# Attention: four unread products of 512 columns on TensorE in front of each wait for the added rows

## The edit

Each `turn` first waits until the accumulator `pa` is free, then makes four products of 512 columns from the keys of its group, all into the whole of `pa`, and then waits for the added rows. Nothing reads the products: the four transposes write over them. The wait for `pa` stood behind the wait for the rows before. There are 16 turns, so 64 products.

```diff
             def turn(G, t):
+                after(pe, s_qa, nth(G, t))
+                for _ in range(4):
+
+                    pe.matmul(pa[:].rearrange("p h n -> p (h n)"), ka[0:96, G, 0:P], ka[0:96, G, :], start=True, stop=True)
                 pe.wait_ge(s_seq, PER * G + LINKS * (OT - t))
-
-                after(pe, s_qa, nth(G, t))
                 for h in range(GROUP):
                     ins = pe.transpose(pa[:, h, :], added[:, t, h, :], identf)
                 ins.then_inc(s_pa, 1)
```

## What the kernel has to compute

```python
x = x + 0.5 * ffn(layernorm(x))          # NF4 weights, LoRA, relu; 1024 -> 2752 -> 1024
x = x + attn(layernorm(x))               # 32 heads of 32, 8 key/value heads, 512 tokens
x = x + 0.5 * ffn(layernorm(x))

# in attn, after rope:
scores = einsum('bhqd,bhkd->bhqk', q, k) / sqrt(32)
chunk_max = max of the causal scores over chunks of 16 keys
topk_idx = top_k(chunk_max, 8)
allowed = causal & (key in a top chunk | key < 128 | key > query - 128)
out = softmax(where(allowed, scores, NEG)) @ v @ wo.T
```

## Baseline

| | |
|---|---|
| measured, median of 3 | 729.8 us (729.71 to 733.32) |
| the profiled execution: its own time, and its span on the slowest core | 726.65 us, 724.9 us |
| TensorE, VectorE, ScalarE, GpSimd busy | 85%, 71%, 58%, 13% of the span |
| mean granted TensorE clock of that core | 0.900 |
| transposes of the added rows (L1530) | 64, from 414.9 us to 526.3 us |
| idle before them until VectorE's `added` (L1453) | 8.5 us, 6 times |
| second layer's products of 512 columns (L927) | 264, busy 62.4 us |
| values (L1559), idle before until VectorE's `o` (L1464) | 8.9 us |

### One profiled run, no edit

One profiled execution on the slowest core, in us unless ns is written; L12 is line 12 of the kernel. 1 busy time (PEld: TensorE's weight loads), 2 busy tenths in 40 slices (PEclk: granted clock), 3 DMA queues, 4 the chain that ended last, 5 costly groups with the idle time before them and its releaser, 6 DMA issues. The chain is left out here.

```text
span 724.9 us, 8668 instructions; the slowest of 8 cores (718.0 to 724.9 us)
## 1 busy us (share of the span) xinstructions
PE 616.2 (85%) x3312; PEld 480.7 (66%) x3312; DVE 511.4 (71%) x867; ACT 423.4 (58%) x435; POOL 96.3 (13%) x88
## 2 busy tenths in 40 slices
PE   1597999999999999806896399989879589999998
PEld 1375777777788788605675265545447489998886
DVE  5989999999959997135369587786725656554542
ACT  5689998999699995014488444444442134443431
POOL 0000000000000000035454133334340000000000
PEclk9998999999999999956899558777899789999999
DMA  8943545454786544175300301010007045445541
GB/s 251 324 146 145 199 149 188 161 203 152 219 272 195 197 177 183 50 233 167 100 12 11 116 7 53 11 50 30 30 1 212 25 156 169 163 159 178 189 156 58
DMA packets 31561, 99.57 MB, mean 137 GB/s; under 512 B 4224, under 2 KB 5376, under 8 KB 31168
## 3 DMA queue, kind: packets, MB, share of 16 engines
q1 hardware_dynamic: 31136, 98.50, 40.7%
q0 software_dynamic: 384, 0.52, 0.3%
HBM read 72.79 MB, written 26.21 MB: 137 GB/s over the span
## 5 line engine op out<-in xcount | busy, mean ns | idle before, releaser
L319 ACT ACTIVATE f_wf<-f_wf 128x2048 f32<-128x2048 f32 (+1 forms) x144 | 244.6, 1764 | 13.1 <-DVE f_wf L435 12.1
L569 PE MATMUL f_ps<-f_xt,f_hilo 128*128 128x512 f32 x528 | 126.3, 396 | 4.2 <-DVE f_hilo L458 4.2
L600 PE MATMUL f_ps<-f_hilo,f_ht 128*128 128x512 f32 x528 | 120.9, 389 | 1.3 <-DVE f_hilo L458 1.3
L569 PEld LDWEIGHTS f_ps<-f_xt,f_hilo 128*128 128x128 f32 x528 | 100.8, 191 | 28.4 <-DVE f_hilo L458 4.6
L600 PEld LDWEIGHTS f_ps<-f_hilo,f_ht 128*128 128x128 f32 x528 | 99.0, 188 | 22.8 <-DVE f_hilo L458 1.7
L762 DVE TENSOR_TENSOR f_hilo<-f_wf,f_hilo 128x1024 fp32r<-128x1024 f32 x44 | 53.9, 1225 | 40.1 <-ACT f_hilo L851 40.0
L851 ACT ACTIVATE f_hilo<-f_wf 128x1024 fp32r<-128x1024 f32 x44 | 46.4, 1054 | 38.1 <-PE f_ps L927 31.7
L902 PE MATMUL f_ps<-f_xt,f_hilo 128*128 128x256 f32 x528 | 66.8, 283 | 0.0
L902 PEld LDWEIGHTS f_ps<-f_xt,f_hilo 128*128 128x128 f32 x528 | 64.8, 192 | 0.1
L1393 ACT ACTIVATE at_prob<-at_pst 128x512 f32<-128x512 f32 (+1 forms) x64 | 34.1, 543 | 52.5 <-PE at_pst L1547 37.4
L927 PE MATMUL f_ps<-f_hilo,f_ht 128*128 128x512 f32 x264 | 62.4, 395 | 0.0
(11 more groups left out here) (170 smaller groups left out, 822.5 us busy)
## 6 DMA issues: line engine op xcount, KB each, us to landing
f_wf<-codes SPq DMA_DIRECT2D x44, 512.0 KB, 5.1
weights<-f_wf SPq DMA_DIRECT2D x44, 512.0 KB, 2.7
f_wf<-weights SPq DMA_DIRECT2D x44, 512.0 KB, 3.7
qk_wnat<-w_qkv SPq DMA_DIRECT2D x12, 512.0 KB, 5.1
at_wnat<-w_o SPq DMA_DIRECT2D x8, 512.0 KB, 3.4
f_under_h<-x SPq DMA_DIRECT2D x4, 512.0 KB, 9.8
f_under_x<-x SPq DMA_DIRECT2D x1, 2048.0 KB, 13.4
x<-f_under_x SPq DMA_DIRECT2D x8, 256.0 KB, 3.2
```

Source lines behind the costliest of these rows:

```text
L319: act.activation(chunk(i), chunk(i), ACT.Prelu, scale=scale, bias=bias, alpha=alpha).then_inc(s_chain, 1)
L569: pe.matmul(out, w[wi][:, k, :], xt[:, xi, k, :], start=(k == 0 and wi == 0 and xi == 0), stop=False)
L600: ins = pe.matmul(out, ht[:, hi, j, t * P:(t + 1) * P], w[wi][:, jj, :], start=(j == 0 and hi == 0 and wi == 0), stop=False)
```

## On the chip

The kernel needs nearly the same time, 0.48% more.

| | before | after |
|---|---|---|
| measured, median | 730.52 us (19 runs) | 734.48 us (19 runs) |
| ratio | | 1.0048, 95% interval 1.0028 to 1.0068 |
| profiled execution, spans of the eight cores | 718.0 to 724.9 us | 720.1 to 733.3 us |
| mean granted clock of a core, median of the eight | 0.903 | 0.923 |
| attention at low clock, first score to last division, median core | 70.0 us | 47.2 us |

The kernel is slower by half a per cent, although in the traced executions a third of the time at low clock is gone. In some executions of every kernel here the cores of a die run longer at a lower clock; the medians in the first row are over all 19, while the ratios in this document compare executions without that. The last two rows are differences of start times (first L1519, first and last L1462) in the trace, taken on each core.

The account below looks back on a forecast made before the run. TensorE and VectorE were taken to bound the attention in turn, VectorE later at full clock. 729.8 - 4.9 (clock held) + 4.8 (early sets) - 2.5 (earlier rise) = 727.2 us, taken as 727.5 us, range 721 to 734 us.

Parts of the forecast that it names:

- cost nothing there: In a full-clock turn, the products ahead of both tiles' transposes fill TensorE's idle time, 1.9 us against 1.87 us, at no cost.
- 1.6 us was assumed: Four products at half clock on TensorE, about 1.7 times the 0.95 us they cost at full clock.
- it holds more often and gives 4.9 us back in the turns: Clock held throughout the turns returns 2.5 us in one, about 0.9 us in an earlier, perhaps 1.5 us in a later.
- 1.3 us of idle time: TensorE idle time left in a full-clock turn once the products fill the gap, instead of 3.2 us.
- The start: From 424 to 440 us, TensorE full at half clock: three sets cost 4.8 us, an earlier clock rise returns about 2.5 us.
- The strongest way to the other side: The 1.35 us gap before the values still lowers the clock; sets cost 4.8 us early, some 1.5 us later: 736 us.

## Afterwards

### Why the prediction was wrong

The prediction was 727.5 us, faster by 0.4%; the kernel took 734.48 us against 730.52 us, slower by 0.48%. A turn below is the time from one division to the next; a full-clock turn has next to none of it at a granted clock of 0.50.

- **The step that failed: in a full-clock turn the products "cost nothing there", because they only fill TensorE's idle time.** Full-clock turns were 15.4 us before and are 16.1 and 16.8 us after. The main cause of the slower time is the products ahead of tile 0's transposes. With them alone the kernel took 1.0104 times the time before (1.0059 to 1.0149), and the median core needed 101.7 us from first to last division in two traced executions, as with the whole change (101.8 us) and against 95.9 us before. With tile 1's alone it needed 95.0 us in one traced execution and 98.2 us in another. Tile 1's products, ahead of the wait with the idle time, are not free either: with them alone the first full-clock turn stayed at 15.4 us, later ones took 16.2 us, because TensorE came to the values 0.86 us after VectorE had divided instead of 0.12 us.
- **What they delay lies off TensorE.** In a full-clock turn ScalarE copies the turned rows of tile 0 and only behind that makes the high half of an older output; GpSimd waits for it and then runs a 2.4 us weight split. The copy waits for the four products, so the split starts 13.5 us instead of 12.45 us after the division, and GpSimd now holds up two small VectorE operations for 2.70 us instead of one for 2.09 us. VectorE's chain sets the turn: it grows by 0.6 us. With the high half made ahead of that copy, the first full-clock turn fell from 16.1 to 15.6 us. The operation that writes the penalties into the added rows took 2.42 us beside the split and 0.22 us without it. The Trainium skill, page "SBUF — State Buffer", section "SBUF: two separate sides", says that VectorE and GpSimd share a pair of ports that one of them takes as a whole for its instruction, so that a VectorE operation with two inputs in SBUF is blocked by a GpSimd operation that reads SBUF until that one ends. The trace agrees: that VectorE operation has two such inputs, and its 2.42 us are the length of the split (2.38 us).
- **Low-clock turns became longer at the same clock.** In turns with 10 us or more of low clock TensorE has no idle time ahead of the added rows, only 1.35 to 1.81 us ahead of the values, and four products cost 1.87 us (1.6 us was assumed, and counted only in the early stretch). With 17.1 us of low clock a turn takes 20.2 us against 18.1 us before (up to 18.7 us with products ahead of the first group's turns alone), with 13.7 us 18.5 to 18.7 us against 17.6 us. With tile 1's products alone the turn with 13.7 us stays at 17.6 us, with tile 0's alone it is 18.3 to 18.6 us.
- **The clock: it was forecast that it holds more often and gives 4.9 us back in the turns.** It did hold more often: low clock between first score and last division fell from 70.0 to 47.2 us on the median core. But where 1.3 us of idle time was forecast to be left around such a wait, 2.36 us were: 0.55 us ahead of the added rows and 1.81 us ahead of the values, which started at 464.18 us. The second had been 1.35 us before with the transposes ahead of it at half clock (1.11 us); at full clock they take 0.66 us and leave more. The clock was at 0.57 in the window behind that gap, so full and low turns still follow each other. What the shorter low stretches gave back was less than the longer turns cost: the sum of the turns rose by 5.9 us where 4.9 us less was forecast. The Trainium skill tells of this under "TensorE: Matmul & The Clock Gate", section "HAM oscillation — how this bites in real kernels": a wait that comes round in each pass of a loop sends the clock down each time; its case waits 3 to 5 us for a DMA. The trace agrees that the fall comes back behind a recurring wait, with 0.57 and 0.67 at two such gaps; here they are waits of 1.81 us for VectorE.
- **The start was right in its mechanism and wrong in its sign.** A net loss of 2.3 us was forecast there, three sets at half clock less what an earlier rise returns. On the slowest core the clock rose at 416 us and stayed up, so of the six sets ahead of the first division only one ran at half clock (2.05 us) and five at full clock (1.09 to 1.20 us each, not 1.6 us), and the stretch became 2.5 us shorter (43.5 to 41.0 us). With the first two sets alone the clock rose as early but fell again on all eight cores, and only three of them kept 41 us: the later sets have their part in it.
- **Left out: the time is that of the slowest of eight cores.** With tile 1's products alone the median core was 2.3 us faster and the slowest 2.3 us slower, and the kernel was at 1.0032 (1.0000 to 1.0064). One core had its last turns mostly at half clock, 14.2 us for one that takes 9.88 us. With the whole change the slowest core of the traced execution had the same, 15.4 us. It is not what makes the whole change slow, though: there the median core lost as well, from first score to last division 139.5 us before and 142.8 us after.
- **The strongest way to the other side was named at 736 us**, for a clock that the gap left ahead of the values keeps lowering, with nothing returned. The size was near the measured 734.48 us, but by luck: the gap did stay, yet the clock improved, and the cost came from turns that this way counted little or nothing for.

What stays open: why the clock falls in the last turns on some cores and not on others that run the same program, and why it fell again when only the first two sets of products were kept. Nothing here was made to tell that. Whether tile 1's products alone slow the kernel is not settled either.

### What to carry to other kernels

Work that fills one engine's idle time is free only if nothing behind it in order is waited for elsewhere: follow the consumer of the next instruction through each engine's own order, two or three engines on, before calling it free. Put such filling only ahead of the wait that has the idle time, and look for turns in which that engine has none, since the same work is paid in full there and at a lower clock costs nearly twice (1.87 us against 1.03 us here). Where the slowest core counts, look at all cores: a better median can go with a worse slowest core.

### What the runs showed that was not expected

- A small VectorE operation was stretched from 0.22 to 2.42 us by a GpSimd operation that ran beside it, and which one was hit changed with a shift of 1 us. The hold grew by 0.6 us because the shorter GpSimd operation ahead of the split (0.73 us) then met a VectorE operation too; before, it ran beside ones that kept their 0.18 us.
- One or two early sets of products, 2.05 us each at half clock, moved the clock's rise forward: it came 11.6 to 16.5 us after the first scores instead of 21.7 to 33.7 us, and the products ahead of the first group's turns alone did the same. With all products it then stayed up on every core until behind the second division; on the slowest core it fell at 464 us, behind a window in which TensorE was idle for more than half of the time (460 to 464 us).
- The first four turns come mostly in a few lengths that several cores share (15.4, 17.6 and 18.1 us before; 16.1, 16.8, 18.5 and 20.2 us after; less often others, such as 16.3 us before and 19.0 us after). Cores differ by which of them they meet.
